# Part of the row gathers of a graph layer moved from indirect DMA to one-hot matmuls on TensorE

**Profiler page.** The page is one execution under the profiler, slowest core; times in us unless marked ns, Lnnn a source line. Parts: engine busy times, 40 slices in busy tenths (PEclk is TensorE's granted clock), DMA queues, the critical chain, the costliest instruction groups (busy, mean ns, idle before and its releaser), DMA issues. The chain is left out here.

```text
span 1080.9 us, 5969 instructions
## 1 busy us (share of the span) xinstructions
PE 331.6 (31%) x942; PEld 206.4 (19%) x953; DVE 525.2 (49%) x1191; ACT 274.4 (25%) x568; POOL 802.9 (74%) x840
## 2 busy tenths in 40 slices
PE   5923544444454431110111101111155555520000
PEld 5812323222232310000000000000133333310000
DVE  5014554555455544444444444444444444456798
ACT  2312333333333332221222212222111111110244
POOL 6777777777777777777777777777777777775773
PEclk9965555555555555555555555555555555555555
DMA  8976767767776766777667666776677777665455
GB/s 257 385 254 214 230 223 231 236 226 225 229 232 224 231 227 218 240 230 227 225 227 231 214 229 225 231 234 227 229 230 242 248 246 244 217 209 174 130 185 159
DMA packets 111584, 245.76 MB, mean 227 GB/s; under 512 B 19141, under 2 KB 51226, under 8 KB 111546
## 3 DMA queue, kind: packets, MB, share of 16 engines
q1 hardware_dynamic: 71130, 135.51, 34.7%
q0 software_dynamic: 39984, 109.21, 34.7%
q10 hardware_dynamic: 432, 0.66, 0.2%
HBM read 129.89 MB, written 115.45 MB: 227 GB/s over the span
## 5 line engine op out<-in xcount | busy, mean ns | idle before, releaser
L315 POOL DMA_INDIRECT rows<-b_table,idx x731 | 697.2, 954 | 222.7 <-issue 203.2
L582 DVE SCALAR_TENSOR_TENSOR acc<-hist,reset,rows 128x256 f32<-128x256 f32 x201 | 99.3, 494 | 412.8 <-DMA rows<-b_table,idx 410.8
L379 ACT COPY hist<-acc 128x512 f32<-128x512 f32 x253 | 148.0, 585 | 587.9 <-DVE hist L582 587.6
L447 PE MATMUL ps_d<-hi,row_of 128*128 128x270 bf16 (+1 forms) x89 | 45.5, 511 | 411.0 <-DVE row_of L601 410.6
L582 DVE SCALAR_TENSOR_TENSOR hist<-acc,reset,rows 128x256 f32<-128x256 f32 x253 | 122.3, 484 | 26.2 <-DVE acc L582 0.5
L582 DVE SCALAR_TENSOR_TENSOR acc<-acc,reset,rows 128x256 f32<-128x256 f32 x253 | 124.7, 493 | 21.2 <-DMA rows<-b_table,idx 10.6
L462 PE MATMUL ps_a<-theta_sb,xt_sb 128*128 128x256 f32 x196 | 99.5, 664 | 88.2 <-DVE a_sb L631 88.2
L427 PE MATMUL ps_b<-diff_sb,conv_t 128*128 128x256 f32 x204 | 98.6, 634 | 31.6 <-ACT conv_t L368 31.6
L447 PEld LDWEIGHTS ps_d<-hi,row_of 128*128 128x128 bf16 x98 | 12.5, 128 | 492.4 <-DVE row_of L601 478.9
L462 PEld LDWEIGHTS ps_a<-theta_sb,xt_sb 128*128 128x128 f32 x196 | 57.6, 324 | 129.4 <-issue 120.4
L448 PE MATMUL ps_d<-lo,row_of 128*128 128x512 bf16 (+1 forms) x96 | 51.0, 531 | 56.3 <-DVE row_of L601 56.3
(11 more groups left out here) (120 smaller groups left out, 317.0 us busy)
## 6 DMA issues: line engine op xcount, KB each, us to landing
runmax<-hist SPq DMA_DIRECT2D x260, 384.0 KB, 2.9
rows<-b_table,idx POOLq DMA_INDIRECT x731, 3.3
b_table<-rows SPq DMA_DIRECT2D x7, 896.0 KB, 8.4
xt_sb<-in_xt SPq DMA_DIRECT2D x49, 128.0 KB, 3.6
early<-in_x SPq DMA_DIRECT2D x12, 512.0 KB
out<-hist SPq DMA_DIRECT2D x11, 512.0 KB, 3.1
xt_sb<-in_xt SPq DMA_DIRECT2D x7, 512.0 KB, 8.7
xt_sb<-in_xt SPq DMA_DIRECT2D x7, 384.0 KB, 7.6
```

The source lines that it names most:

```text
L315: pool.indirect_dma_start(out=rows[:, PLACE[k], :], out_offset=None, in_=b_table, in_offset=bass.IndirectOffsetOnAxis(ap=idx[:, k:k + 1], ...
L379: nc.scalar.copy(hist[:, slot:slot + n - 1, :], acc[:, at:at + n - 1, :]).then_inc(s_copied, 1)
L447: pe.matmul(dst_rows[:, at:at + n], row_of[:], hi[:, at:at + n], start=True, stop=False)
L582: nc.vector.scalar_tensor_tensor(new, former, reset[:, k:k + 1], row_at(k), ALU.min, ALU.max).then_inc(s_fold, 1)
```

**Timings so far.**

- time, median of 3 runs: 1080.29 us (1080.25 to 1081.34)
- the profiled execution's own time: 1082.8 us
- its span in the trace: 1080.9 us
- GpSimd busy: 802.9 us (74%)
- VectorE busy: 525.2 us (49%)
- TensorE busy, matmuls: 331.6 us (31%)
- ScalarE busy: 274.4 us (25%)
- mean busy share of the DMA engines in 300 to 500 us: 0.69

**Computes.**

```python
# x: 6250 x 256 f32; src, dst: 100000 edges, sorted by dst
x_src, x_dst = x[src], x[dst]
theta_x = (x_dst - x_src) @ theta_w.T + theta_b
phi_x = x_src @ phi_w.T + phi_b
e = relu(theta_x + phi_x)
out = segment_max(e, dst, num_segments=6250)    # 0 where a node has no edge
return layernorm(x + where(isfinite(out), out, 0))
```

**Modification.** Of the 731 gathers from the table, 28 are left out: the first step of 28 chosen groups. Their rows are made in seven batches of four steps (4 x 128 = 512 rows). In the first 25 groups the table is read back in pairs of tiles and split into three bf16 parts whose sum is the f32 value, which stay in SBUF. For a batch the 512 source indices are broadcast to all partitions; for each of the 49 node tiles VectorE compares them with the tile's node numbers (a one-hot of 128 x 512, bf16), and TensorE multiplies the three parts with it, for both halves of the columns: six matmuls of 512 columns, summed over the tiles in PSUM. The result is transposed by TensorE and stored as four rows (far). The row conversions and the reading of the marks take place one to three groups later than before, and A is computed from group 234 on, two tiles per group. A is computed where the parts lay before.

```diff
+HOT = 6
+PRODUCT_SPANS = ((27, 61, 6), (61, 95, 6), (95, 123, 6), (123, 151, 6), (151, 179, 6), (179, 205, 6), (205, 231, 5))
+
+
+def build(nc, x, xt, src, src_t, dst, theta_t, phi_t, theta_b, phi_b, out):
     N, D = x.shape
     NT = (N + P - 1) // P
...
-    EARLY_GROUPS = [6 + 2 * e for e in range(EARLY)]
+    EARLY_GROUPS = [8 + 2 * e for e in range(EARLY)]
     EARLY_OF = {START[g]: e for e, g in enumerate(EARLY_GROUPS)}
-    CONVERT_AT = {2 * e: e for e in range(EARLY)}
+    TURN_ROW_AT = {2 * e: e for e in range(EARLY)}
+    TURNED_ROW_AT = {2 * e + 1: e for e in range(EARLY)}
+    CONVERTED_AT = {2 * e + 3: e for e in range(EARLY)}
+
+
+    PAIRS = (NT + 1) // 2
+    PRODUCTS = len(PRODUCT_SPANS)
+    HOT_AT = {g: [] for g in range(NG)}
+    PRODUCT_OF = {}
+    BATCH_GROUPS = []
+    for b, (begin, stop, apart) in enumerate(PRODUCT_SPANS):
+        for t in range(NT):
+            HOT_AT[begin + 4 + t * (stop - begin - 4) // NT].append((b, t))
+        first = stop + 6 if stop % 2 else stop + 7
+        BATCH_GROUPS.append([first + apart * j for j in range(AT_ONCE)])
+        for j, g in enumerate(BATCH_GROUPS[b]):
+            assert START[g] not in EARLY_OF and g < NG and (b + 1 == PRODUCTS or g < PRODUCT_SPANS[b + 1][1] + 2)
+            PRODUCT_OF[START[g]] = (b, j)
+    SPLIT_BY = PAIRS + 2
+    EVACUATE_AT = {stop: b for b, (_, stop, _) in enumerate(PRODUCT_SPANS)}
+    TURN_AT = {stop + 1: b for b, (_, stop, _) in enumerate(PRODUCT_SPANS)}
+    FAR_AT = {stop + 2: b for b, (_, stop, _) in enumerate(PRODUCT_SPANS)}
+    SOURCES_AT = {begin - 6: b for b, (begin, _, _) in enumerate(PRODUCT_SPANS)}
+    SHORT_AT = {begin: b for b, (begin, _, _) in enumerate(PRODUCT_SPANS)}
+    assert SPLIT_BY <= PRODUCT_SPANS[0][0]
     MARK_AT = {4 + 4 * t: t for t in range(NT)}
+    SIGN_AT = {6 + 4 * t: t for t in range(NT)}
     EDGES_AT, ENDS_AT = 4 + 4 * NT, 8 + 4 * NT
-    A_AT = {204 + t: t for t in range(NT)}
+    A_FROM = PRODUCT_SPANS[-1][1] + 3
+    A_AT = {A_FROM + i: [t for t in (2 * i, 2 * i + 1) if t < NT] for i in range((NT + 1) // 2)}
...
+
...
+        shared = sb("shared", [P, NT * D * SPLITS // 2])
+        xt_sb = shared[:, 0:2 * CHUNK * D].rearrange("p (j k n) -> p j k n", k=KC, n=P)
+        split = shared[:].bitcast(BF16).rearrange("p (s t d) -> p s t d", s=SPLITS, d=D)
+        a_sb = shared[:, 0:NT * D].rearrange("p (t d) -> p t d", d=D)
+        xt_late = shared[:, NT * D:(NT + 2 * CHUNK) * D].rearrange("p (j k n) -> p j k n", k=KC, n=P)
+        assert (NT + 2 * CHUNK) * D <= NT * D * SPLITS // 2
+        work = sb("work", [P, 4 * D + max(4 * D, HOT * AT_ONCE * P // 2)])
+        b_pair = work[:, 0:4 * D].rearrange("p (i j d) -> p i j d", i=2, d=D)
+        rest = work[:, 4 * D:8 * D].rearrange("p (i j d) -> p i j d", i=2, d=D)
+        turned = work[:, 0:KC * AT_ONCE * P].rearrange("p (k e) -> p k e", k=KC)
+        hot = work[:, 4 * D:4 * D + HOT * AT_ONCE * P // 2].bitcast(BF16).rearrange("p (i e) -> p i e", i=HOT)
+        assert KC * AT_ONCE * P <= 4 * D
+        far = sb("far", [P, AT_ONCE, D])
+        sources = sb("sources", [P, AT_ONCE, P], I32)
+        short_sources = sb("short_sources", [P, 2, AT_ONCE * P], I16)
...
                 if t >= 2 * CHUNK:
                     sp.wait_ge(s_amm, t - 2 * CHUNK + 1)
-                sp.dma_start(xt_flat[:, t % (2 * CHUNK)],
+                sp.dma_start(late_flat[:, t % (2 * CHUNK)],
                              xt[t].rearrange("p k n -> p (k n)")).then_inc(s_at[t % (2 * CHUNK)], 16)
 
-            sp.wait_ge(s_bmm, NT)
-            for t in range(2 * CHUNK):
-                load_tile(t)
+            pairs = b_table.rearrange("(t p) d -> p t d", p=P)
+            by_step = src_t.rearrange("(a k) e -> a k e", a=1)
+
+            def load_pair(i):
+                if i >= 2:
+                    sp.wait_ge(s_rest, i - 1)
+                n = min(2, NT - 2 * i)
+                sp.dma_start(b_pair[:, i % 2, 0:n], pairs[:, 2 * i:2 * i + n]).then_inc(s_pair[i % 2], 16)
+
+            sp.wait_ge(s_bout[0], 16 * (CHUNKS + 1) // 2)
+            sp.wait_ge(s_bout[1], 16 * (CHUNKS // 2))
+            for i in range(2):
+                load_pair(i)
             for g in range(NG):
+                if 1 <= g < PAIRS - 1:
+                    load_pair(g + 1)
+                if g in SOURCES_AT:
+                    b = SOURCES_AT[g]
+                    if b:
+                        sp.wait_ge(s_short, b)
+                    k0, apart = START[BATCH_GROUPS[b][0]], START[BATCH_GROUPS[b][1]] - START[BATCH_GROUPS[b][0]]
+                    sp.dma_start(sources[:], by_step[:, k0:k0 + (AT_ONCE - 1) * apart + 1:apart, :].broadcast_to(
+                        [P, AT_ONCE, P])).then_inc(s_sources, 16)
+                if g == A_FROM - 2:
+                    sp.wait_ge(s_hotused, PRODUCTS * NT)
+                    for t in range(2 * CHUNK):
+                        load_tile(t)
                 n, slot = STOP[g] - START[g], g % HELD * GROUP
                 if g < LATE:
...
-                if g in A_AT and A_AT[g] + 2 * CHUNK - 2 < NT and A_AT[g] >= 2:
-                    load_tile(A_AT[g] + 2 * CHUNK - 2)
+                if g - 1 in A_AT:
+                    for t in A_AT[g - 1]:
+                        if t + 2 * CHUNK < NT:
+                            load_tile(t + 2 * CHUNK)
...
-                if g in CONVERT_AT:
-                    e = CONVERT_AT[g]
-                    if e:
-                        act.wait_ge(s_cb, e)
-                        nc.scalar.copy(early[:, e - 1, :], ps_b[:, 0, :]).then_inc(s_cbe, 1)
+                if 2 <= g < PAIRS + 2:
+                    i = g - 2
+                    n = min(2, NT - 2 * i)
+                    act.wait_ge(s_rest, i + 1)
+                    nc.scalar.copy(split[:, 1, 2 * i:2 * i + n, :], rest[:, i % 2, 0:n]).then_inc(s_split2, 1)
+                if g < PAIRS:
+                    n = min(2, NT - 2 * g)
+                    act.wait_ge(s_pair[g % 2], 16 * (g // 2 + 1))
+                    nc.scalar.copy(split[:, 0, 2 * g:2 * g + n, :], b_pair[:, g % 2, 0:n]).then_inc(s_split1, 1)
+                if g in CONVERTED_AT:
+                    e = CONVERTED_AT[g]
+                    act.wait_ge(s_cb, e + 1)
+                    nc.scalar.copy(early[:, e, :], ps_b[:, 0, :]).then_inc(s_cbe, 1)
+                if g in TURNED_ROW_AT:
+                    e = TURNED_ROW_AT[g]
                     act.wait_ge(s_ct, e + 1)
                     nc.scalar.copy(conv_t[:].rearrange("p k n -> p (k n)"), ps_t[:, 0, :]).then_inc(s_cte, 1)
-                if g == 2 * EARLY:
-                    act.wait_ge(s_cb, EARLY)
-                    nc.scalar.copy(early[:, EARLY - 1, :], ps_b[:, 0, :]).then_inc(s_cbe, 1)
...
-                if g in MARK_AT:
-                    t = MARK_AT[g]
+                if g in SIGN_AT:
+                    t = SIGN_AT[g]
                     act.wait_ge(s_dstrow, t + 1)
-                    nc.scalar.activation(signs[:], dst_rows[:, 0:STEPS], ACT.Sign, bias=node_up[:, t:t + 1],
+                    nc.scalar.activation(dst_rows[:, 0:STEPS], dst_rows[:, 0:STEPS], ACT.Sign, bias=node_up[:, t:t + 1],
                                          scale=-1.0, accum_out=in_row[:, t:t + 1]).then_inc(s_inrow, 1)
+
+                if g in SHORT_AT:
+                    b = SHORT_AT[g]
+                    act.wait_ge(s_sources, 16 * (b + 1))
+                    if b >= 2:
+                        act.wait_ge(s_hot, NT * (b - 1))
+                    nc.scalar.copy(short_sources[:, b % 2, :],
+                                   sources[:].rearrange("p k e -> p (k e)")).then_inc(s_short, 1)
+                if g in EVACUATE_AT:
+                    b = EVACUATE_AT[g]
+                    act.wait_ge(s_hotused, NT * (b + 1))
+                    if b:
+                        act.wait_ge(s_turned, b)
+                    for k in range(KC):
+                        nc.scalar.copy(turned[:, k, :],
+                                       ps_a[k][:].rearrange("p j d -> p (j d)")).then_inc(s_prodev, 1)
+                if g in FAR_AT:
+                    b = FAR_AT[g]
+                    act.wait_ge(s_turned, b + 1)
+                    if b:
+                        act.wait_ge(s_fold, START[BATCH_GROUPS[b - 1][-1]] + 1)
+                    for k in range(2):
+                        nc.scalar.copy(far[:, 2 * k:2 * k + 2, :], ps_a[k][:]).then_inc(s_far, 1)
 
             for i in range(HELD):
...
             for g in range(NG):
-                if g in CONVERT_AT:
-                    e = CONVERT_AT[g]
+                if g in TURN_ROW_AT:
+                    e = TURN_ROW_AT[g]
                     if e:
-                        product(e - 1)
+                        pe.wait_ge(s_cte, e)
                     for k in range(KC):
                         mm = pe.transpose(ps_t[:, 0, k * P:(k + 1) * P], early[:, e, k * P:(k + 1) * P], ident[:])
                     mm.then_inc(s_ct, 1)
```

(112 more changed lines are left out.)

**Predicted.** The prediction took GpSimd's issue of row gathers as the bound: 1080.3 - 35.2 (28 gathers) + 6 (waits on TensorE) + 2 (last stage) + 4 (stretched gathers) = 1057 us, range 1044 to 1088 us.

**After the run.** Run time went down by 2.2%.

| | before | after |
|---|---|---|
| time, median of 8 runs | 1080.92 us | 1057.59 us (1055.12 to 1058.65) |
| ratio, 95% interval | | 0.978 (0.9769 to 0.9791) |
| span of the profiled execution | 1080.9 us | 1056.1 us |

A forecast was written before the change was run, and what follows sets the result against it.

The forecast's parts named there:

- The gain: Gather stage: 28 row gathers fewer on the path that sets the end, 1.26 us each, 35.2 us saved.
- The size of the give-back, 12 us: Added work's cost against the saving: 6 us waits on TensorE, 2 us last stage, 4 us gathers stretched by one-hots.
- TensorE, 8 us of the sum: Two TensorE costs: 6 us of in-order waits in the first two batches, 2 us at the end.
- 6 us on in-order waits for TensorE in the two crowded batches: First two batches share TensorE with row conversions; VectorE and ScalarE waiting on it give back some 6 us, an estimate.
- 2 us on the last stage: At the end, two output tiles per group cost 4.1 us at half clock against 3.8 us for three gathers; loss 2 us.
- VectorE's stretch of the gathers, 4 us of the sum: One-hots on VectorE lengthen neighbouring gathers: 343 x 0.01 to 0.03 us is 3 to 10 us, taken as 4 us.
- The clock: Load brings TensorE's full clock for most of each batch; rival: half clock, 1200 or 1095 us; slower overall 0.23.

**Why the prediction came out at the measured time, with terms that did not.**

The main cause: the kernel's end is set by GpSimd's unbroken chain of row gathers, and 28 fewer of them take away 28 x 1.258 = 35.2 us; the added instructions of VectorE make the other 703 gathers longer, 15 ns on average, and so give back some 8 to 11 us. With the added work kept and the 28 gathers put back the kernel took 1092.4 us, 34.8 us above the changed kernel (1057.6 us) and 10.9 us above the one before; with VectorE's one-hots and split subtractions both cut to four columns it took 1049.4 us.

- **The gain.** The prediction took the gather chain as the bound and 1.26 us as the price of each gather, 35.2 us in all. That holds: the chain fell from 919.9 to 895.7 us and the span by nearly the same, 24.8 us, and the gathers' price shows in full when they are put back (34.8 us).
- **The size of the give-back, 12 us.** It measured 11.0 us in the chain and 10.9 us in the medians with the gathers put back (7.9 us in that run's own chain), so 1057 us met 1057.6 us. But two of the three terms behind the 12 us were not there, and one that was there was missing from the sum; that the errors cancelled is luck.
- **TensorE, 8 us of the sum.** The prediction put 6 us on in-order waits for TensorE in the two crowded batches and 2 us on the last stage. Neither is there: GpSimd's waits never exceeded the 0.3 us issue gap, VectorE was idle before none of the 28 folds that read a row made on TensorE, and it waited for the late A tiles 4.2 us in all, without a gap of GpSimd growing by it. With only one of the three parts multiplied, 1372 matmuls fewer, the kernel took 1057.0 us, the same. The step that failed is that a tight engine was taken to cost something. GpSimd may run six groups ahead of the fold, and no lag here was long enough to stop it.
- **VectorE's stretch of the gathers, 4 us of the sum.** The prediction sized it by a mark's overlap (0.98 us for a gather of 0.95) and for one-hots alone, and for those 4 us was about right: the 82 gathers that ran beside one averaged 1003 ns, 82 x 0.055 = 4.5 us, and gathers in the batches took 964 ns, and 953 ns when the one-hots were cut to four columns. The other half was not in the sum at all, and that is the term that failed: the two subtractions that split the table, 25 pairs, only between 75 and 200 us. There the gathers took 1009 ns, and 952 ns with the subtractions cut and the same bytes still read back; the 25 gathers that ran beside one lost 5.2 us, and with the subtractions cut the kernel took 1052.9 us, 4.7 us less. The trace of the kernel before could have warned of it: its last groups form late_max from two SBUF tiles, and gathers beside that took 1.13 to 1.20 us, where the rest took 0.95.
- **The clock.** The prediction's condition was that the load would bring the full clock; else TensorE would have bound the kernel at 1095 to 1200 us. It did: 0.96 of full speed was granted between 300 and 500 us, where it was 0.53 before, and the 512-column matmuls took 473 us busy, where the prediction had 412 us for them at the full clock. With a third of the new matmuls the same stretch was granted 0.72.

The mechanism: a gather that starts inside certain VectorE instructions is held until that instruction ends. Two kinds do it here, those with both inputs in SBUF and the one-hots, if they began 0.08 us or more before the gather and still run 0.16 us after its start: 31 of 31 such gathers were over 0.98 us in the kernel before and 94 of 99 after; where the same instructions began later it was 0 of 14 and 7 of 84. Folds with one input in PSUM that began as early held none, 0 of 62 before and 0 of 83 after. One gather that started inside a 0.69 us subtraction had 0.39 us of it still ahead 0.12 us after its own start, and took 0.95 + 0.38 = 1.33 us. The Trainium skill (SBUF — State Buffer, section "Who interferes with whom") states that VectorE and GpSimd share a pair of SBUF ports, that a VectorE instruction with two SBUF inputs contends with a GpSimd instruction that reads SBUF, and that the one that comes second is blocked for the whole of the other. The trace agrees in the two kinds of folds and in how long a gather is held. The other way round it does not agree in full: a fold with two SBUF inputs that began 0.41 us into a gather (978.97 after 978.56 us in the kernel before) took its usual 0.48 us, and the measurement decides. That it is the port, and not another step that both share, no run here separates. What is settled is that VectorE's instructions do it and not the added transfers: when the instructions were cut and the transfers stayed, the gathers were short again.

Open: with both cut, 33.7 of the 35.2 us come back in the chain and 32.1 us in the medians. What the rest is made of isn't measured; it is within what single profiles differ by, as two with the same work on VectorE have chains of 895.7 and 892.4 us. Writing each one-hot a second time should have cost another 3 to 6 us if the amount of VectorE's work were what counts. The kernel took 1059.4 us, not clear of noise, and 41 gathers beside a one-hot were over 0.98 us where it had been 42: what counts is where a gather's start falls in the instruction, and 123 of the 168 gathers beside a one-hot started less than 0.08 us after it began, or before.

**What to carry to other kernels.**

Where an engine that issues transfers sets the end without a break, price the removed issues in full, and price the added work by whether it makes one of the remaining issues longer: a few ns times 700 outweighs hundreds of us of matmuls in another engine's slack. Before adding work to VectorE beside a queue of gathers, look in the trace of before for gathers that are longer than the rest and see which instruction they start in (here, those with both inputs in SBUF), and how long before the gather it began. A sum that meets the time is no proof of its terms: the run with the gain undone and the cost kept (here +10.9 us) and one run for each cost show which term was real. Single profiles of the same work differed here by 3 us in the chain, so a term of that size is read from the gathers of its own stage.

**What the hardware showed that was not expected.**

- A VectorE instruction with two SBUF inputs holds an indirect gather that starts 0.08 us or more after it, until it ends: 0.95 us became 1.33 us beside a subtraction of 0.69 us. The fifty subtractions cost the kernel about 5 us, although VectorE was busy only 61% of the span.
- A gather holds a one-hot too. The 77 one-hots that began 0.45 to 0.70 us after a gather's start took 0.47 us in the median, and most of them ended 1.06 us after that start; the other 266 took 0.33 to 0.35 us with few exceptions. That lengthens VectorE's work and not the chain.
- With one input in PSUM the same fold, as long (0.48 to 0.49 us), left every gather at 0.95 us. Where an operand lies, and when the instruction began, decided, not how long VectorE was busy.
- Taking away two thirds of the new matmuls lowered TensorE's busy time only from 701.8 to 526.4 us: the clock granted between 300 and 500 us fell from 0.96 to 0.72, and a one-hot matmul took 528 ns on average for 388.
